# Gate logits through the V and output matmuls, and work moved between engines, in a one-core attention and mixture-of-experts kernel

## The chip, the cores and the metric

The kernel runs on one core of a Trainium2 chip. TensorE (PE in the profile; its weight loads are PEld), VectorE (DVE), ScalarE (ACT), GpSimd (POOL) and SyncE (SP) work side by side, each on its own list of instructions, and meet through semaphores. The metric is the device time of one execution in microseconds (us). Three executions of the kernel before took 492.17 to 492.42 us, with a median of 492.4.

## The reference

The input is 8 images of 16 x 16 tokens with 256 channels. Each image goes through a LayerNorm, single-head attention along its rows and along its columns (two separate softmaxes, with a distance bias), an output projection and a residual. A second LayerNorm feeds a mixture of 8 experts of which each token uses two.

```python
x = x + conv(_ln_c(x), Wq, bq, Wk, bk, Wv, bv, Wo, bo, sigma)
# in conv, for rows (r) and columns (c):
#   attn = softmax(q k^T - gw * dist);  out = r_attn v + c_attn v;  return out Wo^T + bo
t = _to_tokens(x)
t = t + _L0_ffn_ref(_ln_t(t), gate_w, w1, w2, w3)
# in the ffn:
#   scores = xt gate_w^T;  probs = softmax(scores);  top 2, renormalised
#   expert_outs = (silu(xt w1^T) * (xt w3^T)) w2^T;  weighted sum of the two experts
```

## The kernel before

Matmuls in fp32r are made exact by splitting each operand into a high part (`_hi`, a copy by ScalarE) and a rest (`_lo`, a subtraction by VectorE); `mm3` issues the three products. The key product is folded: Q is x_n (Wq^T Wk), so S = Q x_n^T, with one extra column of V that carries a bias (`cq`). `vo` is Wv^T Wo^T, so V already holds the output projection.

**Phase 1** is a software pipeline over images. `phase1` calls `step(i, par, lags)` on every engine for steps 0 to 10. In step i an image is handled in several ages: NOW is image i (its transposes `norm_t`, then Q and V), LAST is image i-1 (scores S, `s_col`, `s_row`, the shift `s_neg`, exponentials, the transposed probabilities), OLD is image i-2 (output matmul O, and `x_sb`, the residual sum), OLDEST is image i-3 (second LayerNorm `xn2`, its transposes, the gate matmuls). Steps 3 to 7 have all four ages. The order on each engine is the order in which the code is written, so an instruction that waits holds up all that stands behind it on its engine. TensorE's order in a step is: transposes of image i, S, O, transposes of xn2, Q, V, gate, transposes of the probabilities.

**One-time setup** ahead of it folds the weights. **Routing** behind it takes the gate logits of all 16 token tiles, finds the top two (`top`, `eq`, `others`), ranks the tokens by a scan (`incl`) and matmuls, and writes a table of slots by one-hot matmuls (`slot_row`). GpSimd then gathers the first 128 tokens from `normed_tokens` (xn2 in DRAM). **Experts**: 36 tiles of 128 slots run through up, hidden and down matmuls. The weights of the first expert are transposed and split in 12 units on the side (`first_t`, `first_hi`, `first_lo`), those of the next expert during the tiles. SP issues the stores of phase 1 and then the loads of the next expert's weights (`load_raw`), four DMAs for each of w1, w3 and w2.

The names below in the profile's lines: `moments` L731 and L734 (LayerNorm statistics), `pT_lo` L801, `xnT_lo` L769, `s_col` and `s_row` L821 and L824, the shift L831 and L834, `x_sb` L843, `p_inv` to `p_col` L856 to L862, `qT_lo` L869, `cq` and `v_lo` L874 and L875.

Of the kernel before, what the change touches and what calls it, by code (L numbers as in the profile page):

```python
# [21 lines left out]
P = 128  # L22
B, H, W, D = 8, 16, 16, 256
# [7 lines left out]
VC = D + 2  # L31
# [18 lines left out]
WARM_NORM = 6  # L50
WARM_FILL = 16
HOT_RANK = 32
HOT_QUARTER = 4
HOT_ROWS = 14
HOT_SPLIT = 8
# [44 lines left out]
def build(nc, x, Wq, bq, Wk, bk, Wv, bv, Wo, bo, sigma, gate_w, w1, w2, w3, out):  # L100
# [4 lines left out]
    with ctx:  # L105
# [22 lines left out]
        logits = sb("logits", [P, TT, E])  # L128
# [31 lines left out]
        woT = sb1("woT", [P, KC, D])  # L160
        bq_bc = sb1("bq_bc", [P, KC, P])
        bv_bc = sb1("bv_bc", [P, KC, P])
        bq_col = sb1("bq_col", [P, KC])
# [6 lines left out]
        v_hi = [sb1(f"v_hi{n}", [P, M2, VC], F32R) for n in range(2)]  # L170
        v_lo = [sb1(f"v_lo{n}", [P, M2, VC], F32R) for n in range(2)]
        gate_sb = sb1("gate_sb", [E, D])
        gateT = sb1("gateT", [P, KC, E])
# [20 lines left out]
        st2 = sb1("st2", [P, M2, 6])  # L194
        mv2 = [sb1(f"mv2_{n}", [P, M2, 2]) for n in range(2)]
        ve2 = sb1("ve2", [P, M2])
        rstd2 = sb1("rstd2", [P, M2])
# [6 lines left out]
        p_row = sb1("p_row", [P, M2, P])  # L204
# [7 lines left out]
        xn2T = sb1("xn2T", [P, KC, IMG])  # L212
# [6 lines left out]
        def sbr(name, shape, dt=F32):  # L219
# [15 lines left out]
        behind = sbr("behind", [P, TT])  # L235
        exp2 = sbr("exp2", [P, TT])
# [36 lines left out]
         p_exp, p_ready, p_t, pt_hi, pt_lo, o_mm, xb_ready, x2_ready, ln2_stats, xn2_ready, xn2_t, xn2T_ready,  # L273
         g_mm) = map(sem, (
             "ln1_stats", "xn_ready", "xn_t", "x_hi", "x_lo", "q_mm", "q_hi", "q_lo", "v_mm", "v_hi_ready",
             "v_lo_ready", "s_mm", "smax_ready", "p_exp", "p_ready", "p_t", "pt_hi", "pt_lo", "o_mm", "xb_ready",
             "x2_ready", "ln2_stats", "xn2_ready", "xn2_t", "xn2T_ready", "g_mm"))
        gate_ready, gw_ready, entry_ready, gates1h_ready, gates_mm, rows_ready = map(sem, (
            "gate_ready", "gw_ready", "entry_ready", "gates1h_ready", "gates_mm", "rows_ready"))
# [18 lines left out]
        XT, Q, V, S, PT, O, G = bank[0], bank[1], bank[2:4], bank[4], bank[5], bank[6], bank[7]  # L298

        FT, RK, TB, GB = bank[0:4], PT, S, O  # L300
# [3 lines left out]
        TOP = [S[:, 2 * m:2 * m + 2] for m in range(M2)]  # L304

# [70 lines left out]

        def units_of(nth, e, more):
# [13 lines left out]
        def _(sp):  # L391
# [14 lines left out]
            def load_raw(e):  # L406


                for n, w in enumerate((w1, w3, w2)):
# [16 lines left out]
            def step(i, par, lags):  # L426
                if lags & OLDEST:
# [7 lines left out]
            with sp.Fori(1, E) as e:  # L435
                load_raw(e)
# [899 lines left out]
```

## Time and profile before

| what | us |
|---|---|
| median of three runs | 492.4 |
| the profiled execution | 491.6 |
| its span on the chip | 489.8 |
| PE busy | 454.9 (93%) |
| DVE busy | 294.4 (60%) |
| POOL busy | 275.8 (56%) |
| ACT busy | 209.0 (43%) |

The profiled execution took 1.8 us more than its span and 0.8 less than the median. The shares of the whole span hide the stages: setup ends at 22, phase 1 at 104, routing and the first gather at 125.6 us, and the expert tiles take the rest. In the page's slices PE is at nine tenths from the thirteenth slice on, which is the experts' part; phase 1 lies in slices 2 to 8, where DVE also stands at six to nine tenths. So the page's totals say little of phase 1, and windows, the chain of waits and the timelines are read instead.

### The profile page before, as it was taken

Reading aid. Unit: us, or ns where it says so; the run is one execution under the profiler, and the core shown is the slowest. Engines: PE = TensorE matmul, PEld = TensorE weight load, DVE = VectorE, ACT = ScalarE, POOL = GpSimd, SP = SyncE. Lnnn points to the kernel's source line nnn. Section 1 sums busy time; section 2 is a strip of 40 time slices with the busy share of each in tenths; the row PEclk is TensorE's granted clock in tenths of the full one; section 3 lists DMA queues with packets and bytes.
Section 4 is the critical chain, followed back from the end, with each engine's and each line's share of the span. In section 5 each row is a group of like instructions: output and inputs, shape, how many; then the busy total and the mean of one; then the engine's idle time right before and its main releaser. Section 6 shows DMA issues by size and latency. Waiting matters only on the chain.

```text
span 489.8 us, 10074 instructions
## 1 busy us (share of the span) xinstructions
PE 454.9 (93%) x2895; PEld 400.3 (82%) x2896; DVE 294.4 (60%) x820; ACT 209.0 (43%) x560; POOL 275.8 (56%) x321
## 2 busy tenths in 40 slices
PE   5997999878899999999999999999999999999990
PEld 4997999766788888888878888888888888888870
DVE  4599999679765565566446645664764466444430
ACT  1244655550355455355345534553553355323320
POOL 8186775202467478478527852885687268623221
PEclk9699999859999999999999999999999999999996
DMA  7801121296087179367516841684575111111211
GB/s 235 313 1 47 65 80 51 75 177 121 23 146 149 33 119 166 60 109 132 105 21 107 137 99 21 107 148 88 97 117 118 32 20 28 32 29 24 31 21 11
DMA packets 81288, 42.77 MB, mean 87 GB/s; under 512 B 60808, under 2 KB 79120, under 8 KB 81008
## 3 DMA queue, kind: packets, MB, share of 16 engines
q1 hardware_dynamic: 73728, 32.64, 31.0%
q0 software_dynamic: 7088, 9.84, 11.9%
q8 instruction: 10, 0.16, 0.1%
q14 instruction: 14, 0.11, 0.1%
q10 hardware_dynamic: 448, 0.01, 0.1%
HBM read 33.30 MB, written 9.18 MB: 87 GB/s over the span
## 4 chain that ended last, share of the span: by engine, by line
PE 75%; DVE 16%; issue 3%; DMA 2%; ACT 1%; POOL 1%; SPq 0%; DVEq 0%; POOLq 0%
PE bank L1047 66%; PE bank L1044 10%; DMA wo_sb<-in_L_conv_Wo_dram 2%; DVE st L731 2%; DVE x_sb L843 1%; DVE s_col L821 1%; DVE qT_lo L869 1%; DVE p_col L862 1%; DVE v_lo L875 1%; DVE pT_lo L801 1%; DVE gates1h L962 1%; DVE bank L831 1%; DVE p_ratio L858 1%; DVE xnT_lo L769 1%; DVE lanes1h L947 1%
## 5 line engine op out<-in xcount | busy, mean ns | idle before, releaser
L1047 PE MATMUL bank<-w_hi,xgT_hi 128*128 128x512 f32 x288 | 122.8, 426 | 4.1 <-issue 4.0
L1047 PE MATMUL bank<-w_lo,xgT_hi 128*128 128x512 f32 x288 | 114.0, 396 | 0.0
L1047 PE MATMUL bank<-w_hi,xgT_lo 128*128 128x512 f32 x288 | 113.4, 394 | 0.0
L979 DVE TENSOR_TENSOR hid<-bank,gated 128x256 f32<-128x256 f32 x144 | 60.1, 418 | 79.8 <-ACT gated L691 79.7
L691 ACT ACTIVATE gated<-bank 128x256 f32<-128x256 f32 x144 | 55.4, 385 | 114.1 <-PE bank L1047 113.9
L983 DVE TENSOR_TENSOR hT_lo<-bank,hT_hi 128x256 fp32r<-128x256 f32 x144 | 59.8, 415 | 66.9 <-ACT hT_hi L695 66.9
L569 POOL DMA_INDIRECT out_dram<-y_sb,scatter_idx x36 | 58.0, 1612 | 74.5 <-DVE y_sb L990 56.3
L1047 PE MATMUL bank<-w2T_hi,hT_hi 128*128 128x256 f32 x288 | 87.0, 302 | 0.9 <-DVE hT_lo L983 0.9
L695 ACT ACTIVATE hT_hi<-bank 128x256 fp32r<-128x256 f32 x144 | 55.0, 382 | 75.4 <-PE bank L1044 75.4
L384 POOL TENSOR_TENSOR w_lo<-wT,w_hi 128x512 fp32r<-128x512 f32 x56 | 78.4, 1714 | 11.1 <-ACT w_hi L673 11.1
L1047 PE MATMUL bank<-w2T_lo,hT_hi 128*128 128x256 f32 x288 | 81.0, 281 | 0.0
L1047 PE MATMUL bank<-w2T_hi,hT_lo 128*128 128x256 f32 x288 | 80.9, 281 | 0.0
L1047 PEld LDWEIGHTS bank<-w_hi,xgT_lo 128*128 128x128 f32 x288 | 54.0, 188 | 12.7
L1047 PEld LDWEIGHTS bank<-w_hi,xgT_hi 128*128 128x128 f32 x288 | 54.4, 189 | 11.3 <-issue 6.0
L1004 DVE STREAM_TRANSPOSE wT<-raw 128x512 f32<-128x512 f32 x84 | 56.7, 695 | 9.8 <-issue 9.0
L1047 PEld LDWEIGHTS bank<-w_lo,xgT_hi 128*128 128x128 f32 x288 | 54.6, 190 | 4.7
L1047 PEld LDWEIGHTS bank<-w2T_hi,hT_hi 128*128 128x128 f32 x288 | 54.7, 190 | 2.7 <-DVE hT_lo L983 1.2
L1044 PE MATMUL bank<-ident,hid 128*128 128x128 f32 x288 | 54.9, 272 | 1.2 <-DVE hid L979 1.2
L1047 PEld LDWEIGHTS bank<-w2T_lo,hT_hi 128*128 128x128 f32 x288 | 54.7, 190 | 1.5
L1047 PEld LDWEIGHTS bank<-w2T_hi,hT_lo 128*128 128x128 f32 x288 | 54.5, 189 | 0.0
L553 POOL DMA_INDIRECT xg<-normed_tokens,gather_idx x36 | 36.5, 1015 | 29.0 <-POOL gather_idx L557 29.0
L1044 PEld LDWEIGHTS bank<-ident,hid 128*128 128x128 f32 x288 | 38.9, 140 | 16.2 <-DVE hid L979 2.0
(215 smaller groups left out, 730.7 us busy)
## 6 DMA issues: line engine op xcount, KB each, us to landing
raw<-in_L_ffn_w_dram SPq DMA_DIRECT2D x84, 256.0 KB, 5.0
raw<-in_L_ffn_w_dram SPq DMA_DIRECT2D x3, 1024.0 KB, 13.4
out_dram<-x_sb SPq DMA_DIRECT2D x8, 256.0 KB, 2.1
normed_tokens<-xn SPq DMA_DIRECT2D x8, 256.0 KB, 2.1
x_sb<-in_x_dram SPq DMA_DIRECT2D x2, 512.0 KB, 5.5
x_sb<-in_x_dram SPq DMA_DIRECT2D x1, 1024.0 KB, 10.9
xg<-normed_tokens,gather_idx POOLq DMA_INDIRECT x36, 2.8
out_dram<-y_sb,scatter_idx POOLq DMA_INDIRECT x36, 3.9
```

What stands on the lines that cost most here:

```text
L384: ns.tensor_tensor(prep_dst(u, w13_lo[par], w2T_lo[par]), prep_src(u, banks), prep_dst(u, w13_hi[par], w2T_hi[par]).bitcast(F32), ALU.subt ...
L553: pool.indirect_dma_start(out=xg[:], out_offset=None, in_=xn2_dram, in_offset=bass.IndirectOffsetOnAxis(ap=idx, axis=0)).then_inc(gathered ...
L569: pool.indirect_dma_start(out=out, out_offset=bass.IndirectOffsetOnAxis(ap=scatter_idx[:, 0:1], axis=0), in_=y_sb[:], in_offset=None, comp ...
L691: nc.scalar.activation(gated[q % 2][:], UP[q % 2][:, 0:QW], ACT.Silu).then_inc(silu_ready, 1)
L695: nc.scalar.activation(hT_hi[q][:], HT[q % 2][:, 0:QW].rearrange("p (c t) -> p c t", c=QC), ACT.Copy).then_inc(hT_hi_ready, 1)
L731: ins = nc.vector.bn_stats(st[:, t, :], src(t))
L769: nc.vector.tensor_tensor(xnT_lo[par][:], XT[:].rearrange("p (c t) -> p c t", c=KC), xnT_hi[par][:].bitcast(F32), ALU.subtract).then_inc(x ...
L979: nc.vector.tensor_tensor(hid[q % 2][:], UP[q % 2][:, QW:2 * QW], gated[q % 2][:], ALU.mult).then_inc(hid_ready, 1)
L983: nc.vector.tensor_tensor(hT_lo[q][:], HT[q % 2][:, 0:QW].rearrange("p (c t) -> p c t", c=QC), hT_hi[q][:].bitcast(F32), ALU.subtract).the ...
L1004: nc.vector.transpose(dst, src).then_inc(prep_t, 1)
L1044: return nc.tensor.transpose(ps, src, ident[0:n, 0:n])
L1047: return nc.tensor.matmul(ps, lhsT, rhs, start=start, stop=stop)
```

## The change

The gate's logits are no longer made from xn2. LayerNorm's scale does not change the order of the logits, so the kernel uses a centred gate. Its product with the residual sum is split into parts: eight columns of V (the gate on x_n, scaled back by `std1`), nine columns of O (Wo and the gate folded into `woT`, the ninth gives the mean), and a bias of nine columns (`bias_g`). Setup gets the centring on DVE, four small matmul pairs (`u`) and two copies; the six `keep_warm` transposes of setup go. The gate matmuls, the transposes of xn2 and their copies go. In their place VectorE joins the parts (`expert_logits`) and GpSimd adds the known part.

LN2's sums of squares move from VectorE (`moments`) to ScalarE (`square`, ACT.Square with an accumulator), and `cq` to ScalarE. VectorE's `v_lo` moves behind the shift (`rest_v`). The row exponentials are written to PSUM. TensorE gets bf16 matmuls (`keep_hot`) ahead of its wait for the probabilities, in step 1 behind the new `gate_bias`.

Behind phase 1, top-k follows the last O directly; `joined(7)` comes after the scan, the last xn2 is made by ScalarE, the order of the first expert's units is changed (a table, `ORDER`), and SP issues the loads of the second expert's w1 and w3 ahead of the last store of xn2. The core of the diff:

```diff
-        p_row = sb1("p_row", [P, M2, P])
+        p_row = S[:, P:P + IMG].rearrange("p (m w) -> p m w", m=M2)
+ORDER = 0, 2, 4, 6, 1, 3, 5, 7, 8, 9, 10, 11
...
             def step(i, par, lags):
+                if lags == OLDEST:
+                    sp.wait_ge(prep_t, 2 * UNITS // 3)
+                    load_raw(1, (0, 1))
                 if lags & OLDEST:
                     sp.wait_ge(xn2_ready, i - 2)
...
+                if lags & LAST:
+                    if lags == NOW | LAST:
+                        pool.wait_ge(bias_summed, 1)
+                    if lags == NOW | LAST:
+                        pool.wait_ge(g_bias_ready, 1)
+                        mean_of(slice(0, 2 * M2))
+                    pool.wait_ge(v_hi_ready, i)
+                    known = logits[:, rows2(i - 1), 0:E]
...
+                    n = i - 3
+                    pool.wait_ge(squared, n + 1)
...
             def step(i, par, lags):
                 if lags & NOW and lags & LAST:
                     norm_hi(i, par)
+                if lags & LAST and lags & OLDEST:
+                    square(i - 3)
                 if lags & LAST:
                     act.wait_ge(smax_ready, i)
...
-                    dve.wait_ge(v_lo_ready, i)
+                    dve.wait_ge(v_hi_ready, i)
+                    if lags == NOW | LAST:
+                        dve.wait_ge(g_bias_mm, 1)
+                        nc.vector.tensor_copy(bias_g[:], bank[6][:, BG:BG + NG]).then_inc(g_bias_ready, 1)
...
+                    if 1 < i < B:
+                        rest_v(i - 1, 1 - par)
...
-            dve.wait_ge(gate_ready, B)
+            ch.wait()
...
+            joined(B - 1)
...
+            def gate_bias():
+                pe.wait_ge(bo_ready, 1)
+                pe.wait_ge(bias_summed, 1)
+                for n in range(3 * KC):
...
-                            ins = mm3(O[:, m * D:(m + 1) * D], (pT_hi[:, c, cols], pT_lo[:, c, cols]),
-                                      (v_hi[par][:, c, 0:D], v_lo[par][:, c, 0:D]), c == 0, c == M2 - 1)
+                            ins = mm3(O[m][:, 0:VO], (pT_hi[:, c, cols], pT_lo[:, c, cols]),
+                                      (v_hi[par][:, c, :], v_lo[par][:, c, :]), c == 0, c == M2 - 1)
...
-                if lags & OLDEST and (lags & NOW or not lags & LAST):
-                    gate(i, par)
                 if lags == NOW | LAST:
-                    keep_warm(WARM_FILL)
+                    gate_bias()
+                    pe.wait_ge(consts, 2 + 9)
+                    keep_hot(HOT_FIRST, 5)
+                elif lags & LAST:
+                    keep_hot(HOT_STEP, 5)
```

Three places in the engines' lists. First step 1 on VectorE, from the last row scores of image 0 to its probabilities; before:

```order
L824 ISA s_max 128x1
L831 TENSOR_SCALAR bank4<-s_max,cq 128x2 x2
L834 TENSOR_SCALAR s_neg<-bank4,cq 128x2 x2
L731 BN_STATS st1<-x_sb 128x6 x4
L734 BN_AGGR mv1<-st1 128x2 x4
L856 RECIPROCAL p_inv<-p_sum 128x4
```

Now:

```order
L901 ISA s_max 128x1
L908 COPY bias_g<-bank6 128x9
L911 TENSOR_SCALAR bank4<-s_max,cq 128x2 x2
L914 TENSOR_SCALAR s_neg<-bank4,cq 128x2 x2
L786 BN_STATS st1<-x_sb 128x6 x4
L789 BN_AGGR mv1<-st1 128x2 x4
L932 RECIPROCAL p_inv<-p_sum 128x4
```

The copy of `bias_g`, which waits for `gate_bias` on TensorE, stands between the scores and the shift.

The same step on GpSimd, from the residual's bias of image 0 to the normalised image 2 (`xn0`); before:

```order
L474 TENSOR_TENSOR x_sb<-x_sb,bo_bc 128x512
L479 AFFINE_SELECT row_bias<-row_bias 128x128
L481 AFFINE_SELECT row_bias<-row_bias 128x128
L457 TENSOR_SCALAR ve1<-mv1 128x4
L458 TENSOR_TENSOR rstd1<-ve1,half 128x4
L466 TENSOR_TENSOR xn0<-x_sb,mv1 128x512
L468 TENSOR_TENSOR xn0<-xn0,rstd1 128x512
```

Now:

```order
L501 AFFINE_SELECT row_bias<-row_bias 128x128
L503 AFFINE_SELECT row_bias<-row_bias 128x128
L485 TENSOR_TENSOR logits<-mv1,bias_g 128x4
L513 TENSOR_TENSOR logits<-logits,bias_g 128x2x8
L515 TENSOR_TENSOR x_sb<-x_sb,bo_bc 128x512
L480 TENSOR_SCALAR ve1<-mv1 128x4
L481 TENSOR_TENSOR rstd1<-ve1,half 128x4
L482 TENSOR_TENSOR std1<-ve1,rstd1 128x4
L485 TENSOR_TENSOR logits<-mv1,bias_g 128x4
L494 TENSOR_TENSOR xn0<-x_sb,mv1 128x512
L496 TENSOR_TENSOR xn0<-xn0,rstd1 128x512
```

The first sum that reads `bias_g` (L485) waits for VectorE's copy, and all of image 2's normalisation stands behind it.

Second a middle step on ScalarE, from the copy of V's second half to the first exponentials; before:

```order
L652 ACTIVATE v_hi1<-bank3 128x258
L621 ACTIVATE logits<-bank7 128x16
L658 ACTIVATE pT_hi<-bank5 128x512
L606 ACTIVATE xnT_hi0<-bank0 128x512
L631 ACTIVATE p_col,p_sum<-s_col,s_neg 128x256
L633 ACTIVATE p_row,p_sum<-s_row,s_neg 128x128
```

Now:

```order
L699 ACTIVATE v_hi0<-bank3 128x266
L703 ACTIVATE pT_hi<-bank5 128x512
L647 ACTIVATE xnT_hi1<-bank0 128x512
L663 ACTIVATE squares,sq2<-x_sb,logits 128x256 x2
L675 ACTIVATE p_col,p_sum<-s_col,s_neg 128x256
L677 ACTIVATE bank4,p_sum<-s_row,s_neg 128x128
```

The two squares stand between the copy of the transposed x_n and the exponentials; GpSimd waits for them.

Third the end of phase 1 on SP, from the last store of the residual; before:

```order
L424 DMA out_dram<-x_sb 128x2x256
L424 DMA normed_tokens<-xn2_1 128x2x256
L435 UNCONDITIONAL_BRANCH
L435 ISA
L415 ISA
L415 DMA raw1<-in_L0_ffn_w1_dram 32x32x64
```

Now:

```order
L443 DMA out_dram<-x_sb 128x2x256
L434 DMA raw1<-in_L0_ffn_w1_dram 32x32x64 x4
L434 DMA raw3<-in_L0_ffn_w3_dram 32x32x64 x4
L443 DMA normed_tokens<-xn2_1 128x2x256
L434 DMA raw2<-in_L0_ffn_w2_dram 32x8x256 x4
```

The last store of xn2 stands behind eight loads of weights, where it stood ahead of all of them.

## Rows read from the trace of the kernel before

**Rows 1.** by stage: stretch, length, busy PE, PEld, DVE, ACT, POOL; clock; DMA

```profile
42.40:82.40 40.00, 39.92 (x339) 39.54 (x339) 37.84 (x157) 23.34 (x78) 29.52 (x34) 1.00 0.20 67
...
90.30:104.00 13.70, 11.86 (x66) 10.63 (x67) 8.11 (x19) 5.90 (x13) 3.13 (x5) 0.69 0.34 91
```

**Rows 2.** the chain that ended last, steps 4 to 9: start, us, what

```profile
58.38 0.84 DVE qT_lo L869 x2
...
64.14 0.77 DVE st L731 x2
...
66.38 0.84 DVE qT_lo L869 x2
...
83.29 1.70 PE bank L1047 x12
...
93.43 2.37 PE bank L1047 x12
```

**Rows 3.** timeline of VectorE, the shift of image 0: start, us, line, out<-in

```profile
29.18 0.35 DVE L834 TENSOR_SCALAR s_neg<-bank,cq 128x2 f32<-128x2 f32 x2
```

**Rows 4.** timeline of TensorE: setup, V(1)'s last matmul, p transposes, last gate

```profile
18.93 1.78 PE L1047 MATMUL bank<-woT,wv_sb 128*128 128x256 f32 x4
...
30.50 0.28 PE L1047 MATMUL bank<-vo_hi,xnT_lo 128*128 128x258 f32 x1
...
90.36 0.66 PE L1044 MATMUL bank<-ident,p_col 128*128 128x128 f32 x4 [1.49 <-DVE p_col L862]
...
101.83 1.87 PE L1047 MATMUL bank<-gateT,xn2T 128*128 128x8 f32 x8 [0.69 <-ACT xn2T L616]
```

**Rows 5.** timeline of GpSimd: a four-column rstd, then LN2 and LN1 passes

```profile
31.76 1.04 POOL L458 TENSOR_TENSOR rstd<-ve,half 128x4 f32<-128x4 f32 x1
...
41.51 0.23 POOL L495 TENSOR_SCALAR ve<-mv 128x2 f32<-128x2 f32 x1 [0.80 <-DVE mv L734]
41.82 0.71 POOL L496 TENSOR_TENSOR rstd<-ve,half 128x2 f32<-128x2 f32 x1
...
46.08 1.04 POOL L468 TENSOR_TENSOR xn<-xn,rstd 128x512 f32<-128x512 f32 x1 [0.18 <-POOL xn L466]
47.08 1.29 POOL L474 TENSOR_TENSOR x_sb<-x_sb,bo_bc 128x512 f32<-128x512 f32 x1
```

**Rows 6.** timeline of ScalarE in a middle step: LN1 split, first exponential

```profile
43.67 0.59 ACT L606 ACTIVATE xnT_hi<-bank 128x512 fp32r<-128x512 f32 x1
47.23 0.51 ACT L631 ACTIVATE p_col<-s_col,s_neg 128x256 f32<-128x256 f32 x1 [2.97 <-DVE s_neg L834]
```

**Rows 7.** short stretches, columns of group 1, clock at a rise and a fall

```profile
20.25:20.50 0.25, 0.25 (x2) 0.18 (x2) 0.25 (x1) 0.00 (x0) 0.00 (x0) 0.91 1.02 410
...
91.75:92.00 0.25, 0.25 (x4) 0.25 (x4) 0.25 (x1) 0.15 (x2) 0.25 (x1) 0.95 0.00 0
```

**Rows 8.** timeline of VectorE: first top-k reduction, last scan of routing

```profile
103.96 0.29 DVE L898 TENSOR_REDUCE top<-logits 128x16 f32<-128x128 f32 x1 [1.59 <-ACT logits L621]
...
108.26 0.42 DVE L907 TENSOR_TENSOR_SCAN incl<-carry,both 128x128 bf16<-128x128 f32 x1
```

**Rows 9.** timelines of TensorE, GpSimd and the DMA issues, routing to first tile

```profile
125.57 0.49 PE L1047 MATMUL bank<-w_hi,xgT_hi 128*128 128x512 f32 x1
...
120.27 1.20 POOL L553 DMA_INDIRECT xg<-normed_tokens,slot_row  x1 [8.16 <-DVE slot_row L957]
...
100.75 10.95 SPq L415 DMA_DIRECT2D raw<-in_L_ffn_w_dram  x12
```

**Rows 10.** the page's DMA issues: count, KB each, median us to landing

```profile
raw<-in_L_ffn_w_dram SPq DMA_DIRECT2D x84, 256.0 KB, 5.0
...
normed_tokens<-xn SPq DMA_DIRECT2D x8, 256.0 KB, 2.1
```

**Rows 11.** one line's DMA, two 64 KB stores queued behind weight loads

```profile
L420 SPq DMA_DIRECT2D normed_tokens<-zeros x2: 592/1042/1492, 8.4 to 9.9; - x2
...
DMA to landing us min/median/max: 12.9/13.5/14.2
```

More of the change, by code:

```diff
@@ L193, in build @@
         rstd1 = sb1("rstd1", [P, TT])
[L194 to L197, printed above, removed]
+        std1 = sb1("std1", [P, TT])
+        sq2 = sb1("sq2", [P, TT])
+        ve2 = sb1("ve2", [P, TT])
+        rstd2 = sb1("rstd2", [P, TT])
+        shift2 = sb1("shift2", [P, TT])
+        squares = sb1("squares", [P, M2, D])
         xn = [sb1(f"xn{n}", [P, M2, D]) for n in range(2)]
@@ L675, in _ @@
             phase1(act, step)
-            first_hi(8, UNITS)
-            act.wait_ge(second_ready, 1)
-            nc.scalar.activation(exp2[:], behind[:], ACT.Exp).then_inc(e_exp, 1)
+            square(B - 1)
+            act.wait_ge(last_rstd, 1)
+            act.wait_ge(xn2_stored[1], 16 * (B // 2))
+            for m in range(M2):
+                t = (B - 1) * M2 + m
+                last = nc.scalar.activation(xn2[1][:, m, :], x_sb[:, t, :], ACT.Identity, bias=shift2[:, t:t + 1], scale=rstd2[:, t:t + 1])
+            last.then_inc(xn2_ready, 1)
+            act.wait_ge(behind_ready, 1)
+            nc.scalar.activation(exp2[:], behind_s[:], ACT.Exp).then_inc(e_exp, 1)
             nc.scalar.activation(fetched[:, 1:2], ident[0:1, 0:1], ACT.Silu)
@@ L706, in tile @@
                 silu(j, 0)
-                unit()
-                unit()
+                if not first:
+                    unit()
+                    unit()
                 silu(j, 1)
@@ L718, in tile @@
                 unit()
+                if first:
+                    unit()
+                    unit()
+            first_hi(8, 10)
             tokens_hi(0)
+            first_hi(10, UNITS)
             experts(act, tile, packed=True)
@@ L1028, in tile @@
                 hidden_lo(j, 3)
+                if first:
+                    unit()
+                    unit()
+                    unit()
             tokens_lo(0)
+            first_lo(8, 9)
             dve.wait_ge(gates_mm, 1)
@@ L1061, in keep_warm, with keep_hot @@
                     transpose(bank[7][:, 0:P], ident[:])
+            def keep_hot(count, b):
+                for n in range(count):
+                    mm(bank[b][:, P * PAIR:2 * P * PAIR], ones[:], lane_no[:].rearrange("p l s -> p (l s)"), True, True)
             keep_warm(WARM_UP)
@@ L1095, in _ @@
             norm_t(0)
+            pe.wait_ge(gateT_ready, 1)
+            for ec in range(KC):
+                for fc in range(KC):
+                    ins = mm(bank[1][:, BG + ec * NG:BG + (ec + 1) * NG], wo_sb[:, fc, ec:D:KC], gateT[:, fc, :], *ends[fc])
+            ins.then_inc(u_mm, 1)
             pe.wait_ge(wv_in, 16)
@@ L1223, in _ @@
             mm(RK[:, E * TT:E * TT + E], ones[:], incl[:, :, TT - 1], True, True).then_inc(rank_mm, 1)
[L1224 to L1228 removed]
+            keep_hot(HOT_RANK, 4)
+            first_t(8, 9)
+            keep_hot(HOT_SLOTS, 6)
             for n in range(K * TT):
```

345 lines of the change are left out of this document (190 added, 155 removed).

## Prediction

> **What bounds the kernel now.** I read the windows by stage first. The change touches nothing behind the first expert tile, so the question is only what happens in the first 130 of 489.8 us. In the middle of phase 1 the window of five steps lasts 40.00 us with PE busy for 39.92, DVE for 37.84 and POOL for 29.52 [rows 1]. PE's busy time has modelled ends, so the chain of waits decides between PE and DVE: from one `qT_lo` to the next, 58.38 to 66.38, every piece of the chain is VectorE's, in a step of 8.00 us [rows 2]. So VectorE's list sets the steps, and what leaves it is worth its time until another loop takes over. Behind phase 1 the window 90.3 to 104 has PE at a clock of 0.69 [rows 1]: that is the last image's way through O, LN2, transposes and gate up to the first top-k reduction at 103.96 [rows 8]. From there routing is a chain of short VectorE operations up to the first up-matmul at 125.57 [rows 9].
>
> **Setup, +1.2.** The fold of the gate into Wo puts four fp32 matmul pairs of nine columns and a ScalarE copy between `norm_t(0)` and the wide Wv matmuls. Eight gate matmuls of eight columns at the lower clock took 1.87 [rows 4], so I price `u` at 1.9. The copy is covered by the `bk` matmuls, which now stand ahead of Wv. Against this, PE's clock rose at 20.25 to 20.50 (granted 0.91 there) [rows 7], behind the Wv matmuls of 18.93, which took 1.78 for four at the lower level [rows 4]; pushed behind the rise they take half. If the rise comes as early as before, the delay is some 0.7; if it comes as late as Wv comes, 1.7 to 1.9. I take 1.2.
>
> **Step 1, the bias, +3.5.** The shift of image 0 ran 29.18 to 29.53 [rows 3], and exponentials, probabilities and so the next step hang on it. Now the copy of `bias_g` stands ahead of it on VectorE. It waits for `gate_bias`, which stands behind V(1) on TensorE, and V(1) ended at 30.78 [rows 4]. Twelve small matmuls at half the 0.23 of the last gate's (1.87 for eight at the lower clock [rows 4]) are 1.4, copy and semaphores about 0.35, then the shift's two halves 0.73 (twice the 0.35 of its second [rows 3]): the shift ends at about 33.0, 3.5 later. Nothing covers this: LN1's moments, which could run meanwhile, stand behind the shift.
>
> **Step 1 on GpSimd, +1.75.** All of image 2's x_n now stands behind VectorE's `bias_g` copy too. From the copy on GpSimd runs a mean (about 0.2), the known logits (0.2), the residual's bias 1.29, ve 0.31, a four-column rstd 1.04 with its wait 1.25, std and mean 0.5, then two passes of some 1.1 with their waits [rows 5], about 5.9. The other way to the next S (shift, exponentials, probabilities, their transposes) takes about 4.4 from the same copy. TensorE's list has `norm_t(2)` ahead of S(1), so S(1) comes 1.5 plus a wake-up of 0.25 later than the shift's delay alone. Before, x_n(2) was ready long ahead. A delay here isn't made good later, since no step has slack.
>
> **Steps 2 to 8, +0.75.** VectorE loses LN2's statistics (0.77 [rows 2] and some 0.35 for the aggregates and gaps) and `cq` (0.25), and gains two joins of nine columns (0.4): its list falls to about 7.2, less by what it waits for in the old order. But a new loop closes. `square` stands on ScalarE behind the copy of x_n's transposes; GpSimd's LN2 waits for it, and on GpSimd the next x_n stands behind that LN2. Around the loop: `norm_t` 0.69, the copy 0.59, two squares at 0.51 each (the exponential with accumulator is the nearest row) [rows 6], a wake-up 0.2, then on GpSimd from ve at 41.51 to the end of the second x_n pass at 47.12, 5.61 [rows 5], of which LN2 is 3.35 and x_n 2.26. That is 8.1 to 8.2 us a step, against 8.00. Before, LN2 waited for VectorE's statistics and its passes lay where GpSimd waited anyway, so it was no loop. Steps 3 to 7 cost 0.15 to 0.2 each, 0.45 more comes from entering the loop late, and step 8, where no x_n follows, gives back 0.1 to 0.2. Bounds: squares at half the price make steps of 7.7 and the sum -1.5; passes drawn out by the longer sharing with VectorE make 8.3 and +1.5.
>
> **The last image, -7.5.** Now O(7) and a join go straight into top-k. The transposes of the probabilities are issued at 90.36 and took 0.66 [rows 4]; the copy and its split cost 0.6 and 0.7 (the x_n copy of the same shape [rows 6]); O is 1.70 at the high clock, as S was at 83.29, or 2.37 with most of it at the low one, as the old O(7) was [rows 2], and up to 2.7 wholly there; two joins 0.4, unit splits of the first expert between them about 0.6, semaphores and waits 0.9. That is 5.4 or 7.0 against 13.6 (90.36 to 103.96 [rows 4, 8]): -8.25 or -6.65. I take -7.5, between. The rows for the two cases are these: in 91.75 to 92.00 PE is busy for all of 0.25 and its clock begins to fall, granted 0.95 [rows 7], and what it had been doing is transposes of first-expert weights and of the probabilities, and an eight-column gate. The bf16 fillers now stand ahead of the probabilities' wait, so the clock has been fed with plain matmuls up to a shorter time before O.
>
> The Trainium skill, "TensorE: Matmul & The Clock Gate", Part 4: PE-mode transpose, says that transposes don't count as busy time for the clock in the way that matmuls do. The row at 91.75 agrees: busy throughout, and falling. By that rule alone O(7) would run at the high clock (sum 0.75 lower), but the rule also speaks against the change: in steps 1 and 2 PE would do hardly anything but transposes while S(1) waits for x_n(2), and the next rival is what it would do there.
>
> **Routing to the first tile, +3.6.** Before, the gather was issued at 120.27, 11.6 behind the last scan (108.26 + 0.42), and the first up-matmul came 5.3 later [rows 8, 9]. The change puts `joined(7)` behind the scan; SP's list then has the store of `x_sb`, eight weight loads, and only then the store of the last xn2, for which the gather waits. From the scan: the join and the store's issue about 1.6; twelve issues took 10.95 [rows 9], so eight take 7.3; the last of them lands 5.0 to 5.4 behind its issue [rows 10], at about 14.2; the store's 256 KB follow in the queue, one more transfer of about 1.0. So the gather goes at 15.2 and the tile starts at 20.5 against 16.9. That the store does not overtake is shown by the two 64 KB stores of setup, issued behind weight loads: they landed in 12.9 to 14.2 [rows 11], where a 256 KB store landed in 2.1 [rows 10]. Bounds: if it is not held, it lands at about 12, and what then ends last is `slot_row`, later by one unit split and three weight operations (1.3); at the other end the queue drains slower, 4.5.
>
> **First tile, 0.** Units moved into the wait for the gather save up to 0.55 in the tile; five in a row behind it can cost 1.2 in the next one. I leave it at nothing with these ends.
>
> **Sum.** 1.2 + 3.5 + 1.75 + 0.75 - 7.5 + 3.6 = +3.3. The profiled execution took 491.6, so 494.9; it lay 0.8 under the median of 492.4, so 495.7 for the median.
>
> **Rivals.** *A, the forecast*: 495.7, with 494 to 497.3 as its own range; 0.44. *B, PE's clock falls in the new gaps*: between the fillers of step 1 and S(1) PE has about 5 us with transposes only, and again ahead of the first tile. Twelve matmuls at the lower clock cost 2.37 against 1.70 [rows 2], so S and O there cost 1.3 more, O(7) at its high price 0.85, and a cold start of the tile about 1: 498.8; 0.16. For it: 91.75 to 92.00; against it: PE stayed at 1.00 through all of 42.4 to 82.4 [rows 1], short waits included. *C, the store is not held behind the loads*: 2.3 less, 493.4; 0.13. *D, faster: VectorE stays the only bound*: if squares and GpSimd's passes leave enough slack that LN2's loop does not close, the steps follow VectorE's shortened list, at about 7.4 with its waits. Seven steps give 7 x 0.6 = 4.2 in place of a loss of 0.75, 490.7. It decides for faster from about 7.5 a step on. For it: ScalarE was idle 2.97 ahead of its first exponential [rows 6], so squares fit; against it: the loop is one of order on GpSimd, whose passes are priced by their own rows. 0.27.
>
> **How the numbers follow.** The likeliest time is A's. The range of 8 in 10 runs from 489.8, a little under D with the tail at the high clock for part of its weight, to 499.0, just above B; C lies within. 0.2% of 492.4 is about 1.0 us, what a measurement here can tell from no change. Faster than 491.4 is most of D: 0.23. Between 491.4 and 493.4 lie the rest of D and half of C: 0.12. The remaining 0.65 is slower: A, B and the other half of C.
>
> **What would show it.** Right: an idle stretch on VectorE ahead of the `bias_g` copy in step 1, ended by TensorE; x_n(2) on GpSimd some 5 us later than before; middle steps of 8.1 to 8.3 with GpSimd and ScalarE on the chain; about 5 to 7 us from the transposes of step 8 to top-k; the first gather issued some 15 us behind the scan, ended by a DMA. Wrong: middle steps under 7.6 (then D), a gather ended by `slot_row` (then C), or steps 1 and 2 shorter by the 5.25 that I add.

## The result, and the profile after

The changed kernel is slower: a median of 504.8 us (502.55 to 505.45, 5 runs) against 492.2 (490.1 to 492.4, 5 runs) of the kernel before. The ratio of the runs is 1.0266 with an interval of 1.0246 to 1.0287 (the quotient of the two medians is 1.0257). The profiled execution took 502.55, its span is 500.8 against 489.8: 11.0 us to explain. The page's busy times and its chain by engine:

```profile
PE 454.8 (91%) x2853; PEld 397.1 (79%) x2854; DVE 289.0 (58%) x794; ACT 218.7 (44%) x613; POOL 280.5 (56%) x340
...
PE 78%; DVE 5%; POOL 4%; DMA 4%; issue 4%; SPq 2%; ACT 2%; DVEq 0%; POOLq 0%; ACTq 0%
```

PE's busy time is what it was (454.9 before) and VectorE's is 5.4 less, so the loss is waiting. This table follows both executions to the same points of the program. "Lag" is how far the changed kernel lies behind.

| point | before | after | lag | added by this stage | predicted |
|---|---|---|---|---|---|
| first Q of image 0 on TensorE | 22.22 | 23.94 | 1.72 | +1.72 | +1.2 |
| first Q of image 1 | 27.67 | 29.88 | 2.21 | +0.49 | 0 |
| shift of image 0, `s_neg` | 29.18 | 34.87 | 5.69 | +3.48 | +3.5 |
| first S of image 1 | 33.57 | 41.37 | 7.80 | +2.11 | +1.75 |
| first `s_col` of image 1 | 35.48 | 44.48 | 9.00 | +1.20 | 0 (rival B) |
| transposes of p, step 8 | 90.36 | 99.78 | 9.42 | +0.42 | +0.75 |
| first top-k reduction | 103.96 | 105.19 | 1.23 | -8.19 | -7.5 |
| first up-matmul | 125.57 | 129.56 | 3.99 | +2.76 | +3.6 |
| end of the span | 489.8 | 500.8 | 11.0 | +7.0 | 0 |

Up to the first tile the changed kernel is 4.0 behind, where the terms said 3.3. Part of that nearness is luck: four points missed upwards by 2.6 together and four downwards by 1.9. The rest, 7.0, is lost where the prediction had nothing.

**Step 1.** Timelines of VectorE, GpSimd and TensorE of the changed kernel; in brackets is the idle time before a row and what ended it:

```profile
34.41 0.17 DVE L908 COPY bias_g<-bank 128x9 f32<-128x9 f32 x1 [3.48 <-PE bank L1129]
...
34.87 0.34 DVE L914 TENSOR_SCALAR s_neg<-bank,cq 128x2 f32<-128x2 f32 x2
...
34.74 0.20 POOL L485 TENSOR_TENSOR logits<-mv,bias_g 128x4 f32<-128x4 f32 x1 [10.93 <-DVE bias_g L908]
...
39.51 1.04 POOL L496 TENSOR_TENSOR xn<-xn,rstd 128x512 f32<-128x512 f32 x1 [0.18 <-POOL xn L494]
...
40.60 1.11 PE L1126 MATMUL bank<-ident,xn 128*128 128x128 f32 x4 [1.56 <-POOL xn L496]
41.37 0.56 PE L1129 MATMUL bank<-xnT_hi,qT_hi 128*128 128x256 f32 x1
```

VectorE stands still for 3.48 ahead of the copy, ended by TensorE; in [rows 3] no wait stands ahead of `s_neg`. GpSimd waits 10.93 for the same copy. From there to the end of x_n(2) it is 5.8 (34.74 to 40.55), priced at 5.9, and TensorE then waits for x_n.

Stretches of the changed kernel, columns as in [rows 1]:

```profile
35.40:40.60 5.20, 1.08 (x8) 0.55 (x6) 4.10 (x16) 4.20 (x17) 4.70 (x8) 0.93 0.01 2
...
41.40:46.70 5.30, 5.30 (x26) 5.30 (x25) 2.85 (x15) 0.83 (x2) 4.25 (x7) 0.50 0.00 2
62.57:94.64 32.07, 31.86 (x254) 29.43 (x253) 27.46 (x110) 23.32 (x88) 24.11 (x31) 1.00 0.20 67
99.78:105.19 5.41, 4.02 (x30) 3.65 (x31) 3.53 (x7) 3.33 (x7) 2.86 (x4) 1.00 0.23 81
```

From the last fillers to the transposes of x_n(2) PE is busy for 1.08 of 5.20, and then these transposes, S(1) and O(0) run at the low level (0.50). S to the first `s_col` takes 3.11 against 1.91: that is the 1.20 in the table. The four middle steps, 62.57 to 94.64, take 8.02 each on average (8.09 but for the last), with the clock at 1.00. The last image goes from its transposes to top-k in 5.41, against 13.60 before ([rows 4] to [rows 8]).

**Middle steps.** The chain that ended last, in order of time (start, us, what), shows GpSimd at the head of a step:

```profile
57.00 1.04 POOL xn L543
58.04 1.01 POOL xn L494
...
59.21 1.05 POOL xn L496
...
60.31 0.65 PE bank L1126 x4
```

Where [rows 2] had VectorE alone, GpSimd's LN2 (L543) now releases its own next LN1 (L494, L496), and that releases TensorE's transposes. Run 9 tests whether this sets the 8.09.

**Routing.** Timelines of VectorE, SP's queue, GpSimd and TensorE of the changed kernel:

```profile
105.19 0.29 DVE L971 TENSOR_REDUCE top<-logits 128x16 f32<-128x128 f32 x1
...
111.18 8.23 SPq L434 DMA_DIRECT2D raw<-in_L_ffn_w_dram  x8
119.45 1.26 SPq L443 DMA_DIRECT2D normed_tokens<-xn  x1
...
125.03 1.13 POOL L591 DMA_INDIRECT xg<-normed_tokens,slot_row  x1 [5.30 <-issue]
...
129.56 0.49 PE L1129 MATMUL bank<-w_hi,xgT_hi 128*128 128x512 f32 x1 [0.57 <-DVE xgT_lo L1047]
```

The last scan starts at 109.48. The store is issued behind eight loads and the gather goes 15.55 behind the scan, where [rows 8, 9] make it 12.01. The 5.30 ahead of it are marked "issue": the view doesn't name what GpSimd's sequencer waited for. That it was the store's landing is shown by run 2, where the store goes first and `slot_row` ends the wait.

**First tiles.** Timelines of VectorE, GpSimd and TensorE of the changed kernel, second tile:

```profile
141.11 2.48 DVE L1078 STREAM_TRANSPOSE wT<-raw 128x512 f32<-128x512 f32 x4
...
144.52 0.38 DVE L1053 TENSOR_TENSOR hid<-bank,gated 128x256 f32<-128x256 f32 x1
...
142.55 3.78 POOL L402 TENSOR_TENSOR w_lo<-wT,w_hi 128x512 fp32r<-128x512 f32 x3 [3.56 <-ACT w_hi L716]
...
147.25 0.99 POOL L591 DMA_INDIRECT xg<-normed_tokens,gather_idx  x1 [0.79 <-POOL gather_idx L595]
...
144.96 0.44 PE L1126 MATMUL bank<-ident,hid 128*128 128x128 f32 x2 [1.17 <-DVE hid L1053]
...
152.92 0.70 PE L1126 MATMUL bank<-ident,xg 128*128 128x128 f32 x2 [3.61 <-DMA xg<-normed_tokens,gather_idx]
```

Two things are to be seen. The units in a row hold up `hid` on VectorE, and PE idles 1.17. And GpSimd, idle for 3.56 until these units' weights reach it from VectorE and ScalarE, splits three units before it comes to the third gather: that is issued 17.5 behind the second (129.72), where it was 13.5 (125.73, 139.26), and PE idles 3.61 for its rows. The stretches between token transposes, of the changed kernel:

```profile
137.86:152.92 15.06, 10.12 (x59) 8.10 (x57) 9.11 (x20) 7.00 (x18) 9.79 (x11) 0.99 0.74 111
...
152.92:154.50 1.58, 1.58 (x8) 1.58 (x9) 0.42 (x1) 0.38 (x1) 1.58 (x2) 0.50 1.33 214
152.92:163.80 10.88, 10.88 (x58) 9.72 (x59) 5.61 (x13) 4.93 (x12) 6.60 (x8) 0.86 0.46 79
```

and the first of them, of the kernel before:

```profile
134.01:143.49 9.48, 9.48 (x60) 8.33 (x59) 6.28 (x15) 5.22 (x13) 4.74 (x6) 1.00 0.71 125
```

15.06 against 9.48 is 5.6, of which 4.9 is PE's idle time; the next tile starts at the low clock and takes 10.88 against 9.50, another 1.4. Together that is the 7.0.

The median lies 2.3 above the profiled execution. Another execution of the same kernel (504.0) explains a part, in the experiments below.

### The profile page after: what moved, and what is told of

Read it like the earlier page. It is cut to its first block, busy times and chain, and to the rows that moved or that the text cites. A ratio compares the mean times of both kernels' runs of the same rounds, so it can differ in the third digit from the quotient of the medians.

```text
span 500.8 us, 10013 instructions
## 1 busy us (share of the span) xinstructions
PE 454.8 (91%) x2853; PEld 397.1 (79%) x2854; DVE 289.0 (58%) x794; ACT 218.7 (44%) x613; POOL 280.5 (56%) x340
## 4 chain that ended last, share of the span: by engine, by line
PE 78%; DVE 5%; POOL 4%; DMA 4%; issue 4%; SPq 2%; ACT 2%; DVEq 0%; POOLq 0%; ACTq 0%
PE bank L1129 69%; PE bank L1126 10%; DMA wo_sb<-in_L_conv_Wo_dram 2%; SPq L434 2%; DMA xg<-normed_tokens,gather_idx 1%; POOL w_lo L402 1%; DMA xg<-normed_tokens,slot_row 1%; POOL x_sb L515 0%; DVE s_col L898 0%; POOL rstd L481 0%; POOL xn L496 0%; POOL xn L494 0%; DVE w2T_lo L402 0%; ACT p_col L675 0%; POOL out_dram L607 0%
## 5 line engine op out<-in xcount | busy, mean ns | idle before, releaser
L1126 PEld LDWEIGHTS bank<-ident,hid 128*128 128x128 f32 x288 | 38.7, 140 | 17.5 <-DVE hid L1053 3.5
```

Of the source, the lines that this page charges most:

```text
L1126: return nc.tensor.transpose(ps, src, ident[0:n, 0:n])
```

## The experiments

Times are medians with their range, and ratios, with their interval, are those of the runs to runs of the kernel before on the same chip, not quotients of medians. A measure for the first tiles in each trace is the time from the first token transposes on TensorE to the second `y_sb` on VectorE: 23.73 before, 30.64 in the changed kernel.

**1. The first tile's weight units back where they stood** (on VectorE and ScalarE alike).

```diff
-                if not first:
-                    unit()
-                    unit()
+                unit()
+                unit()
                 hidden(j, 0)
...
                 hidden_lo(j, 3)
-                if first:
-                    unit()
-                    unit()
-                    unit()
...
-            first_lo(9, 10)
+            first_lo(9, UNITS)
```

> The changed kernel with the first expert tile's weight units where they stood before the change: two ahead of the first hidden product, one behind it, one later, none at the tile's end; the last first-expert split goes ahead of the tiles again. The order theory says that the 7 us lost between the first up-matmul (129.56, 4.0 late) and the third tile's tokens (152.92, 9.4 late) come from the units at the tile's end: five in a row on VectorE and ScalarE ahead of the second tile's first hidden product (2.5 us), and GpSimd's third gather behind three late unit splits (issued 147.25 against 139.26 before). It expects 6 to 8 us less than the changed kernel's 504.8, about 497, the third gather issued about 14 us behind the second as before, and no idle time of TensorE above 1.5 us in the first three tiles. The rival is that the gather is slow because the early loads of the second expert's weights contend with it: then the time stays within 1.5 us of 504.8.

497.2 (496.5 to 499.7), ratio 1.0112 (1.0078 to 1.0146): 7.6 less than the changed kernel's median. Timelines of GpSimd and TensorE:

```profile
133.47 1.02 POOL L591 DMA_INDIRECT xg<-normed_tokens,gather_idx  x1 [0.81 <-POOL gather_idx L595]
137.69 2.55 POOL L402 TENSOR_TENSOR w_lo<-wT,w_hi 128x512 fp32r<-128x512 f32 x2 [3.20 <-ACT w_hi L716]
...
147.36 0.99 POOL L591 DMA_INDIRECT xg<-normed_tokens,gather_idx  x1 [0.79 <-POOL gather_idx L595]
...
151.59 0.39 PE L1115 MATMUL bank<-ident,xg 128*128 128x128 f32 x2
```

The third gather goes 13.9 behind the second, no idle time stands before its transposes, and the measure is 24.18. The place of the units costs the first tiles their 6.5. In this execution the first gather went 18.0 behind the scan, not 15.5; whether that hangs on the edit stays open.

**2. The last store of xn2 ahead of the loads.**

```diff
-                if lags == OLDEST:
-                    sp.wait_ge(prep_t, 2 * UNITS // 3)
-                    load_raw(1, (0, 1))
                 if lags & OLDEST:
                     sp.wait_ge(xn2_ready, i - 2)
...
-            load_raw(1, (2,))
+            load_raw(1, (0, 1, 2))
```

> The changed kernel with the last store of xn2 ahead of the second expert's loads of w1 and w3, as before the change. The order theory says that the first gather waits only for that store: it expects the gather about 12 us behind the last scan instead of 15.5, the first up-matmul 2.5 to 3.5 us earlier, and the loss of 7 us in the first tiles unchanged, so 501.3 to 502.3. The rival is that the slot table and the gate products end last anyway: then the first up-matmul moves by less than 1 us and the time stays above 503.8. A second rival is that the later loads hold up the units of the first tile: then the gain at the first up-matmul is lost again in the tiles.

503.4 (502.1 to 505.9), ratio 1.0234 (1.0194 to 1.0273): no gain that the intervals show. Timelines of SP's queue, GpSimd and TensorE:

```profile
117.06 0.36 SPq L443 DMA_DIRECT2D normed_tokens<-xn  x1
117.46 5.90 SPq L434 DMA_DIRECT2D raw<-in_L_ffn_w_dram  x6
...
123.94 1.20 POOL L588 DMA_INDIRECT xg<-normed_tokens,slot_row  x1 [2.34 <-DVE slot_row L1028]
...
130.73 0.51 PE L1123 MATMUL bank<-ident,xg 128*128 128x128 f32 x2 [2.29 <-DMA xg<-normed_tokens,slot_row]
```

The gather goes 12.6 behind the scan (111.35), ended by `slot_row`: the store no longer holds it. But now its rows take 6.8 to reach PE, where they took 3.0 in the changed kernel and 3.9 before. The weight loads run at the same time: from 125 to 127 the DMA engines moved 195 GB/s, in the changed kernel 18. From scan to PE it is 19.4, against 18.6. The wait was only moved, and the expected 2.5 to 3.5 us didn't come.

**3. The `bias_g` copy behind shift and moments, on VectorE alone.**

```diff
                     dve.wait_ge(v_hi_ready, i)
-                    if lags == NOW | LAST:
-                        dve.wait_ge(g_bias_mm, 1)
-                        nc.vector.tensor_copy(bias_g[:], bank[6][:, BG:BG + NG]).then_inc(g_bias_ready, 1)
...
                     rest_moments(i)
+                if lags == NOW | LAST:
+                    dve.wait_ge(g_bias_mm, 1)
+                    nc.vector.tensor_copy(bias_g[:], bank[6][:, BG:BG + NG]).then_inc(g_bias_ready, 1)
```

> The changed kernel with one thing moved: in step 1 VectorE waits for the gate bias and copies it behind the shift and the LN1 moments, no longer ahead of the shift. GpSimd's order is as in the changed kernel. The order theory says that S(1) waits for GpSimd's x_n of image 2, which waits for the same copy, so taking VectorE's shift out of the wait gives nothing: within 1 us of 504.8, S(1) again at about 41.4, the shift at about 31.5 instead of 34.87. The rival is that VectorE's 3.5 us are what costs: then 501 to 502.

501.8 (501.7 to 503.1), ratio 1.0219 (1.0183 to 1.0255). The shift comes at 30.91 without a wait, yet S(1) comes 13.87 behind the first S, as in the changed kernel (13.96): GpSimd's x_n(2) still stands behind the copy. Timelines of GpSimd and TensorE:

```profile
34.18 0.20 POOL L485 TENSOR_TENSOR logits<-mv,bias_g 128x4 f32<-128x4 f32 x1 [10.56 <-DVE bias_g L919]
...
40.05 1.12 PE L1126 MATMUL bank<-ident,xn 128*128 128x128 f32 x4 [4.21 <-POOL xn L496]
```

Step 1 gains nothing. The total, 3 us less than the changed kernel's and within what the rival said, isn't explained by it: the intervals overlap, and here the profiled execution had O(7) at the high clock. Beside the changed kernel's profiled execution, which had that too, it is 0.8 less (501.77 against 502.55), and 0.44 of this stands already at the first `s_col` (29.30 against 29.74).

**4. The same, and on GpSimd rstd and x_n(2) ahead of the bias.**

```diff
+                if lags == NOW | LAST:
+                    pool.wait_ge(ln1_stats, 2)
+                    rstd1_of(rest_part(0))
+                    normed(2, 0, True)
                 if lags & LAST:
                     if lags == NOW | LAST:
                         pool.wait_ge(bias_summed, 1)
```

> As the run with the shift first, and on GpSimd the rstd and x_n of image 2 stand ahead of the wait for the gate bias as well. The order theory expects S(1) some 4.5 to 5.5 us earlier than the changed kernel's 41.37, TensorE's gap ahead of it short enough that S(1) and O(0) run at the high clock (another 1.2), and all of it kept: 498 to 500. The rival is that step 2 or the loop of LN2 on GpSimd makes the time up again: then the third scores are late by as much as before and the time stays above 503.

498.0 (496.8 to 499.6), ratio 1.0141 (1.0098 to 1.0183). Timeline of TensorE:

```profile
35.67 0.60 PE L1131 MATMUL bank<-ident,xn 128*128 128x128 f32 x4
36.03 0.36 PE L1134 MATMUL bank<-xnT_hi,qT_hi 128*128 128x256 f32 x1
```

S(1) comes 9.12 behind the first S instead of 13.96, the transposes take 0.60 instead of 1.11 and the first S 0.36 instead of 0.56. From the first `s_col` of image 0 to that of image 1 it is 8.67 instead of 14.74: 6.1 gained, and kept up to the last image (58.48 to its `s_col` against 64.90). So VectorE's wait and GpSimd's order hold the same step: with VectorE's alone undone (run 3) nothing moves. GpSimd's alone was not undone. With both undone the clock doesn't fall.

**5. The changed kernel once more.**

> The changed kernel itself, unaltered, so that the other runs of this group have it beside them on the same chip. Every theory expects 502.5 to 505.5, 2.3 to 2.9% above the kernel before.

503.5 (503.0 to 507.3), ratio 1.0267 (1.021 to 1.0325). The first tiles measure 30.34 again. But from the last `s_col` to top-k it is 11.92, not 10.55. Two stretches of this execution ahead of O(7):

```profile
102.80:103.20 0.40, 0.08 (x1) 0.11 (x2) 0.40 (x2) 0.40 (x2) 0.40 (x1) 0.66 0.00 0
103.20:103.60 0.40, 0.40 (x3) 0.40 (x4) 0.40 (x2) 0.40 (x1) 0.40 (x1) 0.50 0.00 0
```

O(7)'s first matmul in its timeline of TensorE:

```profile
103.87 0.57 PE L1129 MATMUL bank<-v_hi,pT_hi 128*128 128x266 f32 x1
```

and the same matmul in the first execution of the changed kernel, with the unit transposes ahead of it:

```profile
102.54 0.72 PE L1126 MATMUL bank<-ident,raw 128*128 128x128 f32 x4 [0.99 <-DVE w_lo L402]
103.01 0.37 PE L1129 MATMUL bank<-v_hi,pT_hi 128*128 128x266 f32 x1
```

The order of work is the same, and in both PE idles 0.99 ahead of the last unit transposes before O(7). In one execution the clock falls there and in the other it doesn't: 1.4 us, part of the 2.3 between profile and median. The rest stays open. In both, O(7) stands behind unit transposes that wait for VectorE's `w_lo`, though the probabilities' split (`pT_lo`) ended at 101.79 in the first; no run moved them.

**6. The loads ahead of the last `x_sb` store**, one step earlier on SP.

```diff
+                if lags == OLD | OLDEST:
+                    sp.wait_ge(prep_t, 2 * UNITS // 3)
+                    load_raw(1, (0, 1))
                 if lags & OLD:
                     sp.wait_ge(x2_ready, i - 1)
```

> The changed kernel with one thing moved on SP: the second expert's loads of w1 and w3 stand ahead of the last store of the residual (which the change put behind the scan), no longer behind it; the last store of xn2 still follows the loads. With the store of xn2 ahead of the loads the gather was issued 3 us earlier and landed no earlier, because it then shared the queues with the loads: it took 6.8 us to TensorE instead of 3.0. The theory now says that it is the start of the loads (1.3 us behind the scan, 7.5 ahead of it in the kernel before) that costs: they should start about 4.5 us ahead of the scan here, be through when the gather goes, and bring the first up-matmul from 20.1 to about 17.2 us behind the scan's start; 1.5 to 3 us less than the changed kernel. The rival says the store behind the loads is what holds the gather wherever the loads start: then the gather moves, but by less than 1.5 us.

500.5 (500.1 to 502.8), ratio 1.0198 (1.0153 to 1.0243): 3.0 below run 5 on the same chip, with intervals that overlap. Timelines of SP's queue and GpSimd:

```profile
107.62 8.61 SPq L434 DMA_DIRECT2D raw<-in_L_ffn_w_dram  x8
...
117.67 0.47 SPq L443 DMA_DIRECT2D normed_tokens<-xn  x1
...
123.95 1.20 POOL L591 DMA_INDIRECT xg<-normed_tokens,slot_row  x1 [2.34 <-DVE slot_row L1031]
```

The loads start 3.7 ahead of the scan (111.35), in the changed kernel 1.7 behind it. Now the store stands behind them and still isn't late: the gather is ended by `slot_row`, and rows are on PE 16.9 behind the scan against 18.6, without a wait of PE for them. Beside run 2 this says that the start of the loads matters, not the store's place in the list.

**7. Runs 1, 4 and 6 together** (the copy behind the split of Q).

> The changed kernel with four places put right together: the first tile's units where they stood before, image 2's x_n ahead of the gate bias on GpSimd, VectorE's copy of the gate bias behind Q's split in step 1, and the loads ahead of the last store of the residual. Theory: the stalls are independent and add, 7.3 + 6.2 + 0.6 + 2.5 less than the changed kernel's 504, so 486.5 to 489.5, below the kernel before. The rival is that one stall covers another (the early tiles wait for loads anyhow): then 490 to 494.

488.5 (487.5 to 490.5, 10 runs), ratio 0.9948 (0.9924 to 0.9973): 0.5% below the kernel before, a small gain, but clear of 1. All three repairs hold at once (8.63 from `s_col` to `s_col` in step 1, 16.9 from scan to PE, 24.09 in the first tiles); the steps stay at 8.09.

**8. As 7, the squares of image i-2 behind the exponentials.**

```diff
-                if lags & LAST and lags & OLDEST:
-                    square(i - 3)
...
                     last.then_inc(p_exp, 1)
+                    if lags & OLD:
+                        square(i - 2)
```

> As the four places together, and ScalarE squares image i-2 behind the exponentials of step i instead of image i-3 ahead of them, so that GpSimd's second LayerNorm no longer waits for the copy of this step's x_n. The loop theory says that the middle steps of 8.09 us are set by the loop x_n, transposes, copy, squares, second LayerNorm, next x_n; without it they should be 7.7 to 7.95 and the whole 0.8 to 2.5 us below the run without this edit. The rival is that the steps are bound by the way through scores, shift, exponentials and Q's split: then the steps stay at 8.05 to 8.2, or grow by what the squares hold up Q's copy.

491.9 (491.5 to 493.3), ratio 1.0019 (1.0002 to 1.0035). Steps of 8.46: the gain of the loop theory didn't come, and the steps grew, as the rival allowed. The chain of this kernel in order of time:

```profile
62.11 0.98 ACT squares L668 x4
63.10 0.72 ACT qT_hi L692 x2
...
64.99 0.50 ACT pT_hi L707
...
65.52 0.69 DVE pT_lo L886
...
66.72 0.41 DVE s_col L898
```

It goes over ScalarE without a gap: squares, the copies of Q, of V and of p, and only then VectorE's splits and next scores. Taking the squares out of GpSimd's loop closed another.

**9. As 7, and GpSimd normalises image i+1 at the head of step i**, ahead of LN2.

```diff
-                if lags & NOW and lags & LAST and lags != NOW | LAST | OLD:
-                    normed(i, par, lags & OLD)
+                if lags == NOW | LAST:
+                    normed(i, par, False)
+                elif lags & NOW and lags & LAST and i + 1 < B:
+                    normed(i + 1, 1 - par, True)
```

> The four places together (units back, shift and image 2 ahead of the gate bias, loads ahead of the last residual store), and from step 2 on GpSimd normalises image i+1 at the head of step i, ahead of the residual's bias and of the second LayerNorm. The loop theory says that the middle steps of 8.09 us are set by x_n, transposes, copy, squares, second LayerNorm, next x_n; with x_n a step ahead there is no such loop and the steps should fall to about 7.8 (the length of the last step, which has no x_n ahead of it, was 7.81), so 1.2 to 1.8 us less than the four places alone (488.5): 486.5 to 487.5. The rival is that the steps are bound by ScalarE or by the way through scores and exponentials at 8.1 anyway, as the run with the squares moved may suggest: then 488 to 489.

489.1 (486.6 to 490.5), ratio 0.9951 (0.993 to 0.9972). Most steps fall from 8.09 to 7.86 (one is 7.99): the loop was GpSimd's order of LN2 before the next x_n. Over all steps only 0.8 is gained, where 1.2 to 1.8 was expected, and the totals of 7 and 9 can't tell it from nothing.

**10. As 9, without any fillers** (`HOT_FIRST` and `HOT_STEP` 0 for 14 and 8).

> As the run with x_n a step ahead, without the bf16 matmuls of steps 1 to 8 (both counts zero). In two executions of the changed kernel, equal instruction for instruction, O(7) ran once at the high clock (12 matmuls 1.6 us apart from first to last, top-k 10.55 behind the eighth image's scores) and once at the low one (2.7 and 11.9). One theory says the fillers hold the clock at least some of the time: without them O(7) is always at the low clock and the clock falls in the middle steps too, 1.5 to 4 us slower than with them. The other says that the middle steps keep the clock by their own matmuls, as in the kernel before (1.00 throughout), and the fillers only add 1 us of TensorE's time to each step: then the steps are as long or 0.1 to 0.2 us shorter and the whole within 1 us or faster.

487.7 (487.3 to 488.5), ratio 0.9934 (0.9909 to 0.9959). The stretch of its middle steps:

```profile
40.00:86.00 46.00, 39.91 (x310) 37.19 (x309) 40.27 (x158) 34.23 (x131) 36.13 (x49) 1.00 0.19 64
```

In this execution the middle steps keep their clock without fillers, with PE busy for 39.9 of 46.0. Step 1 is 0.7 shorter without them (7.91 from `s_col` to `s_col`). O(7) ran at the low level: 11.97 from the last `s_col` to top-k. As run 9's did so too (11.96), this doesn't show that fillers would have kept it.

**11. As 9, ten fillers more behind the p transposes of step 8.**

```diff
                 if lags == LAST | OLD | OLDEST:
+                    keep_hot(10, 4)
                     first_t(4, 6)
```

> As the run with x_n a step ahead, and ten more bf16 matmuls behind the transposes of the probabilities of step 8, where TensorE waits 0.4 and 1.0 us ahead of O(7). The clock theory says that the spread between executions of the changed kernel (502.6 or 504.8) comes from the clock at O(7), which falls or not in the wait ahead of it; with the fillers there it stays at the high level in every execution: top-k 10.6 us behind the eighth image's scores, all runs within 0.6 us of each other and at the lower end of the run without it, 0.7 to 1.5 us below its median. The rival says that the spread has another source, such as the loads: then it stays as wide.

488.1 (487.0 to 488.8), ratio 0.9932 (0.9912 to 0.9951). O(7) ran at the high level in the profiled execution (10.56 to top-k). The runs spread over 1.8 us, less than the 3.9 of run 9, but more than the 0.6 expected. If O(7) ran high in all of them, which only the profiled one shows, another source is left.

**12. As 9, with fillers in step 8 alone, eight and ten.**

> All that helped, together: units back, image 2's x_n and the shift ahead of the gate bias, loads ahead of the last residual store, x_n a step ahead, and the bf16 matmuls only in step 8 (eight ahead of the wait for the probabilities, ten behind their transposes). The fillers of steps 1 to 7 held nothing (clock 1.00 in the middle steps with and without them) and in step 1 held up the probabilities' transposes by 0.7 us; those of step 8 kept O(7) at the high clock (top-k 10.56 us behind the eighth image's scores against 11.97 without). Theory: the two gains add, 0.7 below the run with fillers everywhere and 1.4 below the run with none: 486.0 to 487.2, ratio to the kernel before 0.989 to 0.992, top-k at 10.5 to 10.6 behind the scores. The rival says that without the fillers of the steps the clock falls ahead of O(7) all the same: then 11.9 there, and about 488.

487.0 (486.0 to 487.6), ratio 0.9921 (0.9904 to 0.9938), the lowest median of all and 3.7 under the kernel before. Its interval overlaps those of runs 7 and 9 to 11, so that the fillers' share isn't shown by the totals. Timeline of VectorE, the first top-k reduction:

```profile
96.66 0.28 DVE L974 TENSOR_REDUCE top<-logits 128x16 f32<-128x128 f32 x1
```

and its stretch up to there, with O(7) in it:

```profile
91.00:96.70 5.70, 4.91 (x40) 4.63 (x41) 3.78 (x9) 3.60 (x7) 2.97 (x4) 1.00 0.26 92
```

Top-k starts 7.3 ahead of [rows 8], with O(7) at full clock.

## Why the prediction was wrong in its size

**The step that failed is "First tile, 0."** It bounded the five units in a row at 1.2 in the next tile, and that wait is there, 1.17. What it left out is GpSimd: each unit passes this engine too, and the gather of the third tile is issued there behind the units' splits. With it fails the prediction's opening, that the change touches nothing behind the first tile: the loss lies from 137.86 to 163.80. Run 1 puts the units back and the measure falls from 30.64 to 24.18. So the term is +7.0 and not 0: the idle 1.17 and 3.61, 0.8 besides in the same stretch, and 1.4 for a start at the low clock. These parts are read from the rows; run 1 undoes them together. This alone carries the time beyond the range (495.7 and 7.0 are 502.7, above 499.0).

**Setup, +1.2**: 1.72, within the 1.7 to 1.9 given for a rise of the clock as late as Wv: the eight Wv matmuls from 18.95 took 3.88, at the low level (0.50 from 20.00 to 22.50). The 0.49 more up to the next Q was not seen. By the rows, ScalarE's copies of `cq` and for the logits stand between those of V, which end at 28.42 where they ended at 25.97, and VectorE's `v_lo` and then the split of x_n wait for them. No run undoes either.

**Step 1, +3.5 and +1.75**: 3.48 and 2.11. The first term's parts add up to 33.3 and 3.7, not 33.0 and 3.5. Runs 3 and 4 show that VectorE's wait costs nothing by itself, as GpSimd's longer way from the same copy covers it, and that both together cost 6.1 with the clock's share.

**Rival B** had a chance of 0.16 and was true in one of its places in the profiled execution: S(1) at the low clock, 1.20 where it said 1.3 for S and O. The transposes ahead of S(1) ran low too, 0.77 up to S(1) against 0.36 in run 4, so 0.41 of the 2.11 is the clock's. In run 5's execution O(7) is a second place. The first tile isn't one: its first up-matmul took 0.49 in both kernels. Run 4 takes the gap away and the low clock with it. Between the fillers and S(1) PE ran transposes and nothing else. The Trainium skill, "TensorE: Matmul & The Clock Gate", Part 4: PE-mode transpose, says that transposes don't count as busy time as matmuls do. The row 35.40 to 40.60 doesn't contradict it, but PE was idle for 4.1 of those 5.2 us, so it doesn't tell the rule from mere idleness. Nor does the prediction's row at 91.75, as PE had idled 1.49 ahead of 90.36 ([rows 4]). The high clock that it was to give O(7) came in the first execution and not in run 5's.

**Steps 2 to 8, +0.75**: 0.42, and 0.06 in run 5's execution. The term's own parts add up to 1.0 to 1.35. The loop over GpSimd's LN2 closes at 8.09, at the forecast's 8.1 to 8.2, and run 9 opens it. Rival D, steps at VectorE's 7.4, falls: even without that loop they take 7.86, and run 8 shows ScalarE close behind.

**The last image, -7.5**: -8.19 in the profiled execution, 1.4 less in run 5's. The two prices, 5.4 and 7.0, are both real (5.41 and about 6.8), and which of them falls due varies from one execution to the next. Their parts add up to 5.6 and 6.6, so that part of the fit is luck.

**Routing, +3.6**: the gather went 15.13 behind the end of the scan, from which the prediction counts, priced at 15.2; its rows then reached PE in 3.0 where they had taken 3.9, so +2.76. Rival C, a store that isn't held, falls. But the reason given, a store that can't overtake, is only half of it: run 2 puts it ahead of the loads and gains nothing.

## What to carry to other kernels

A unit of work that is moved is to be followed through the list of every engine that it passes, to the DMA that is issued behind it there: here a gather that left 4 us later cost most of 7 us. Where two lists hold the same step, opening one can show nothing (VectorE's alone, in run 3), so their repairs are also tried together. A transfer that is let out ahead of others needn't land early if they run beside it (run 2); here it helped to start the others sooner (run 6).

## What the runs showed of the hardware

- The same order of work ran O(7) at either level of TensorE's clock (first matmul 0.37 or 0.57) in two executions, behind the same wait of 0.99. Ten more bf16 matmuls ahead of it went with the high level in both profiled executions that had them (runs 11 and 12). Of the eleven without them, of the changed kernel and its variants, four had the high level too, so two of two doesn't show that they hold it.
- A gather of 128 rows reached PE in 3.0 behind weight loads that had been issued before it, and in 6.8 beside loads of SP's queue (run 2). The Trainium skill, "DMA: Bandwidth & Descriptors", Issuing engines are not separate DMA queues, says that transfers of all engines run on the same 16 DMA engines and interleave; these rows agree.
- PE kept its full clock through 46 us of middle steps, busy for 39.9 of them, without a filler (run 10). The fillers of step 1 cost 0.7, and those of the middle steps weren't needed there.
